# Centred down weights, a sum-of-squares norm and a reordered tail in a post-norm attention and expert kernel

**Trace summary.** The page is one execution under the profiler, slowest core; times in us unless marked ns, Lnnn a source line. Parts: engine busy times, 40 slices in busy tenths (PEclk is TensorE's granted clock), DMA queues, the critical chain, the costliest instruction groups (busy, mean ns, idle before and its releaser), DMA issues.

```text
span 63.1 us, 949 instructions; the slowest of 8 cores (58.6 to 63.1 us)
## 1 busy us (share of the span) xinstructions
PE 54.9 (87%) x286; PEld 43.4 (69%) x286; DVE 38.2 (61%) x115; ACT 30.1 (48%) x59; POOL 30.3 (48%) x49
## 2 busy tenths in 40 slices
PE   5997999999999999999999999999329999999100
PEld 1313668598999799789989999856113777889000
DVE  0002559789902998097577998958560896525830
ACT  2507544999374792424622564360891045613230
POOL 6200853999898908947990000000099944000610
PEclk9999999888888888888888888888865555888855
DMA  0399999982000000000000000000000000000022
GB/s 0 73 314 279 200 232 260 301 330 110 0 0 0 0 10 0 0 0 0 0 5 0 0 10 0 5 0 0 0 0 0 0 0 0 0 0 0 0 83 83
DMA packets 2020, 3.62 MB, mean 57 GB/s; under 512 B 224, under 2 KB 1120, under 8 KB 2016
## 3 DMA queue, kind: packets, MB, share of 16 engines
q1 hardware_dynamic: 1872, 3.47, 19.2%
q10 hardware_dynamic: 144, 0.10, 0.6%
HBM read 3.31 MB, written 0.26 MB: 57 GB/s over the span
## 4 chain that ended last, share of the span: by engine, by line
PE 67%; DMA 11%; ACT 6%; SPq 3%; POOL 3%; issue 2%; DVE 2%; POOLq 1%; ACTq 0%
DMA xn_sb<-xn 11%; PE ps L448 8%; PE ps L451 7%; PE ps L449 7%; PE ps L394 6%; PE ps L526 4%; PE ps L408 4%; PE ps L527 4%; PE ps L529 4%; PE ps L409 3%; PE ps L412 3%; POOL hs L328 2%; PE ps L500 2%; ACT prob L655 2%; PE ps L424 2%
## 5 line engine op out<-in xcount | busy, mean ns | idle before, releaser
L448 PE MATMUL ps<-x1T_hi,up_hi 128*128 128x256 f32 (+1 forms) x30 | 10.2, 341 | 0.0
L684 ACT ACTIVATE sg<-ps 128x256 f32<-128x256 f32 (+1 forms) x14 | 5.8, 414 | 8.9 <-PE ps L451 8.8
L451 PE MATMUL ps<-x1T_lo,up_hi 128*128 128x256 f32 (+1 forms) x30 | 9.8, 325 | 0.0
L449 PE MATMUL ps<-x1T_hi,up_lo 128*128 128x256 f32 (+1 forms) x30 | 9.7, 322 | 0.0
L948 DVE TENSOR_TENSOR h<-h,ps 128x512 f32<-128x512 f32 x8 | 5.1, 682 | 4.0 <-PE ps L500 4.0
L328 POOL TENSOR_TENSOR hs<-hf_sh,hs 64x512 fp32r<-64x512 f32 x1 | 1.3, 1271 | 12.3 <-ACT hs L724 12.3
L691 ACT ACTIVATE h_hi<-h 128x512 fp32r<-128x512 f32 x8 | 4.7, 624 | 4.8 <-PE ps L529 4.8
L448 PEld LDWEIGHTS ps<-x1T_hi,up_hi 128*128 128x128 f32 x30 | 6.6, 220 | 0.5 <-issue 0.3
L451 PEld LDWEIGHTS ps<-x1T_lo,up_hi 128*128 128x128 f32 x30 | 6.6, 220 | 0.2
L449 PEld LDWEIGHTS ps<-x1T_hi,up_lo 128*128 128x128 f32 x30 | 6.6, 221 | 0.0
L284 POOL TENSOR_TENSOR up_lo<-up_raw,up_hi 128x256 fp32r<-128x256 f32 (+1 forms) x9 | 6.3, 700 | 0.7
(11 more groups left out here) (128 smaller groups left out, 122.4 us busy)
## 6 DMA issues: line engine op xcount, KB each, us to landing
up_raw<-up SPq DMA_DIRECT2D x1, 576.0 KB, 9.0
dn_raw<-dn SPq DMA_DIRECT2D x1, 576.0 KB, 10.8
xT_sb<-xt SPq DMA_DIRECT2D x2, 256.0 KB, 4.4
xn_sb<-xn SPq DMA_DIRECT2D x2, 256.0 KB, 6.2
up_raw<-up SPq DMA_DIRECT2D x1, 512.0 KB, 9.8
out<-res SPq DMA_DIRECT2D x2, 128.0 KB, 1.7
const_sb<-const SPq DMA_DIRECT2D x1, 160.0 KB, 7.2
sel_raw<-sel SPq DMA_DIRECT2D x1, 128.0 KB, 10.2
```

The costliest lines, as they stand in the source:

```text
L448: pe.matmul(dst, up_hi[:, u, :], x1T_hi[:, a:e], start=True, stop=False)
L449: pe.matmul(dst, up_lo[:, u, :], x1T_hi[:, a:e], start=False, stop=False)
L451: return pe.matmul(dst, up_hi[:, u, :], x1T_lo[:, a:e], start=False, stop=True)
L684: act.activation(sg[:, n % SG_SLOTS, 0:e - a], bank(g_bank, g_col, g_col + e - a), ACT.Silu).then_inc(sg_ok, 1)
```

**Timings so far.**

| | before |
|---|---|
| median of runs | 64.98 us |
| the profiled execution's own time | 65.25 us |
| span from first to last instruction, slowest core (7) | 63.1 us |
| spans of the 8 cores | 58.6 to 63.1 us |
| busy: TensorE, VectorE, ScalarE, GpSimd | 54.9, 38.2, 30.1, 30.3 us |
| chain that ended last | TensorE 67%, DMA 11%, ScalarE 6% |
| granted TensorE clock, mean of core 7 and of core 4 | 0.798, 0.950 |

**Task.**

```python
# x: (4, 1024, 128) fp32; 16 experts, inner width 64, top 2
f = x @ W + b
a = softmax(f @ f.T + clip(|i - j|, 0, 10) * 0.01)
x = layernorm(x + a @ f)
g = sigmoid(x @ gate_w + gate_b)               # (.., 16)
v, i = top_k(g, 2);  v = v / v.sum(-1)
mlp = lambda x, wg, wu, wd: (silu(x @ wg) * (x @ wu)) @ wd
x = x + mlp(x, shared) + sum_k v_k * mlp(x, expert i_k)
x = layernorm(x)                               # (x - mean) / sqrt(var + 1e-5), no scale
```

**Change tried.** The down weights get their mean over the 128 output columns taken away on the chip (`sum_dn` on VectorE, `centre_dn` on GpSimd). The residual is the output of a norm and has mean zero, so the sum has mean zero too, and the second norm needs only a sum of squares: ScalarE squares the accumulated bank, TensorE adds the squares up against a vector of ones, and the transposed values are only scaled. The last pair is one fp32 product into the common bank. h_hi and h_lo have a slot for each of the first seven pairs (in the memory of the attention's pT), without reuse; the spread routing weights have a bank for each pair but the last. The shared expert's hs is made before silu(12) and silu(13), and its down product follows the last up product. The down products are split into a high and a low part in the list, and the order of the lists changes. Not shown below: the semaphores' names, a shorter guard against zero logits, and logits(0) one place earlier.

```diff
     NB = S // BANK
     TB = BANK // P
     SG_SLOTS = 4
-    H_SLOTS = 4
+    SPLIT_DN = QN - 1
     N_WARM = 9
     ROWS = P // (2 * E)
     assert OWN == BANK and 2 * I == P and 2 * E == 32 and HT == 2 and NB == 2
...
 
         sg = sb("sg", [P, SG_SLOTS, OWN])
         h = sb("h", [P, QN, OWN])
-        h_hi, h_lo = sb("h_hi", [P, H_SLOTS, OWN], F32R), sb("h_lo", [P, H_SLOTS, OWN], F32R)
+        h_hi, h_lo = (t[:].rearrange("p a t s -> p (a t s)")[:, 0:SPLIT_DN * OWN].rearrange("p (q s) -> p q s", q=SPLIT_DN)
+                      for t in (pT_hi, pT_lo))
         silu_load = sb("silu_load", [P, 1])
         sg_sh, hf_sh = sb("sg_sh", [I, OWN]), sb("hf_sh", [I, OWN])
         hs = sb("hs", [P, OWN], F32R)
         yT = sb("yT", [P, OWN])
-        stats2, mean_var2 = sb("stats2", [P, QT, 6]), sb("mean_var2", [P, QT, 2])
-        var_eps2, rstd2, shift2 = sb("var_eps2", [P, QT]), sb("rstd2", [P, QT]), sb("shift2", [P, QT])
+        y_sq = sb("y_sq", [P, OWN])
+        var_eps2, rstd2 = sb("var_eps2", [P, QT]), sb("rstd2", [P, QT])
         res = sb("res", [P, QT, P])
 
         ps = ctx.enter_context(nc.psum_tensor("ps", [P, 8 * BANK], F32))
...
         Z_BANK = 0
 
         M_BANK = 1
-        W_BANK = (4, 5, 1, 6, 7)
+        W_BANK = (4, 5, 1, 6, 7, 2, 3, 4)
         D_BANK = 0
         Y_BANK = (1, 6, 7, 4)
+        V_BANK = (5, 2)
 
 
 
...
         W_WAS = [max([n for n, piece in enumerate(PIECES) if b in (piece[3], piece[5])], default=None) for b in W_BANK]
-        DVE_LO = (3, 5, 6, 7)
+        DVE_LO = (1, 5, 6)
 
         def pool_lo(q):
...
                 pool.wait_ge(eps_ok, half + 1)
                 pool.tensor_tensor(rstd[:, cols], var_eps[:, cols], minus_half[:], ALU.pow).then_inc(rstd_ok, 1)
 
+            def centre_dn(n):
+
+                a, e = C_PARTS[n]
+                pool.wait_ge(dn_sum_ok, n + 1)
+                pool.tensor_scalar(dn_mean[:, a:e], dn_mean[:, a:e], 1.0 / P, None, ALU.mult).then_inc(dn_mean_ok, 1)
+                pool.wait_ge(dn_mean_ok, n + 1)
+                pool.tensor_tensor(dn_c[:, a:e, :], dn_raw[:, a:e, :], dn_mean[:, a:e].unsqueeze(2).broadcast_to([P, e - a, P]),
+                                   ALU.subtract).then_inc(dn_c_ok, 1)
+
             def split_dn(n):
 
                 a, e = DN_PARTS[n]
-                pool.tensor_copy(dn_hi[:, a:e, :], dn_raw[:, a:e, :]).then_inc(dn_hi_ok, 1)
+                pool.tensor_copy(dn_hi[:, a:e, :], dn_c[:, a:e, :]).then_inc(dn_hi_ok, 1)
                 pool.wait_ge(dn_hi_ok, n + 1)
-                pool.tensor_tensor(dn_lo[:, a:e, :], dn_raw[:, a:e, :], dn_hi[:, a:e, :].bitcast(F32),
+                pool.tensor_tensor(dn_lo[:, a:e, :], dn_c[:, a:e, :], dn_hi[:, a:e, :].bitcast(F32),
                                    ALU.subtract).then_inc(dn_lo_ok, 1)
 
             xT_low(1)
...
             split_up(7)
             split_up(8)
             pool.wait_ge(dn_in, 16)
+            root(1)
+            centre_dn(0)
+            centre_dn(1)
+            pool.wait_ge(dn_c_ok, len(C_PARTS))
             split_dn(0)
-            root(1)
             split_dn(1)
             split_dn(2)
             pool.wait_ge(hs_hi_ok, 1)
@@ -327,12 +343,10 @@
             pool.wait_ge(dn_lo_ok, len(DN_PARTS))
             pool.tensor_tensor(hs[I:P, :], hf_sh[:], hs[0:I, :].bitcast(F32), ALU.subtract).then_inc(hs_lo_ok, 1)
             pool.wait_ge(hs_lo_ok, 1)
-            for q in range(QN):
+            for q in range(SPLIT_DN):
                 if q not in DVE_LO:
                     pool.wait_ge(h_hi_ok, q + 1)
-                    if q >= H_SLOTS:
-                        pool.wait_ge(dn_ps, q - H_SLOTS + 1)
-                    pool.tensor_tensor(h_lo[:, q % H_SLOTS, :], h[:, q, :], h_hi[:, q % H_SLOTS, :].bitcast(F32),
+                    pool.tensor_tensor(h_lo[:, q, :], h[:, q, :], h_hi[:, q, :].bitcast(F32),
                                        ALU.subtract).then_inc(h_lo_ok, 1)
             for half in range(2):
                 cols = slice(half * HT, (half + 1) * HT)
...
                     pe.wait_ge(h_lo_ok, pool_lo(q))
 
-            def down(q):
-                slot = q % H_SLOTS
+            def down_high(q):
                 pe.wait_ge(dn_lo_ok, dn_part(q))
                 pe.wait_ge(h_hi_ok, q + 1)
-                pe.matmul(bank(D_BANK), dn_hi[:, q, :], h_hi[:, slot, :], start=False, stop=False)
-                pe.matmul(bank(D_BANK), dn_lo[:, q, :], h_hi[:, slot, :], start=False, stop=False)
+                pe.matmul(bank(D_BANK), dn_hi[:, q, :], h_hi[:, q, :], start=False, stop=False)
+                pe.matmul(bank(D_BANK), dn_lo[:, q, :], h_hi[:, q, :], start=False, stop=False)
+
+            def down_low(q):
                 wait_h_lo(q)
-                pe.matmul(bank(D_BANK), dn_hi[:, q, :], h_lo[:, slot, :], start=False, stop=q == QN - 2).then_inc(dn_ps, 1)
-
-            def last_down(half):
-
-                q = QN - 1
+                pe.matmul(bank(D_BANK), dn_hi[:, q, :], h_lo[:, q, :], start=False, stop=False)
+
+            def down_full(q):
+                pe.wait_ge(dn_c_ok, len(C_PARTS))
+                pe.wait_ge(h_ok, q + 1)
+                pe.matmul(bank(D_BANK), dn_c[:, q, :], h[:, q, :], start=False, stop=True).then_inc(d_ps, 1)
+
+            def sum_squares(half):
+
                 if half == 0:
                     pe.wait_ge(su_ok, N_PIECES)
                     pe.wait_ge(h_ok, QN)
-                    pe.wait_ge(hf_sh_ok, 1)
-                    pe.wait_ge(h_hi_ok, q + 1)
-                for t in range(half * HT, (half + 1) * HT):
-                    rows = slice(t * P, (t + 1) * P)
-                    pe.matmul(bank(Y_BANK[t], 0, P), h_hi[:, q % H_SLOTS, rows], dn_hi[:, q, :], start=True, stop=False)
-                    pe.matmul(bank(Y_BANK[t], 0, P), h_hi[:, q % H_SLOTS, rows], dn_lo[:, q, :], start=False, stop=False)
-
-            def last_down_low(half):
-
-                q = QN - 1
-                wait_h_lo(q)
-                for t in range(half * HT, (half + 1) * HT):
-                    pe.matmul(bank(Y_BANK[t], 0, P), h_lo[:, q % H_SLOTS, t * P:(t + 1) * P], dn_hi[:, q, :], start=False,
-                              stop=False)
+                pe.wait_ge(y_sq_ok, half + 1)
+                for j in range(HT):
+                    c = half * HALF + j * P
+                    last = pe.matmul(bank(V_BANK[half], j, j + 1), y_sq[:, c:c + P], nc.const_aps.tensor(1.0, [P, 1], F32),
+                                     start=True, stop=True)
+                last.then_inc(v_ps, 1)
 
             def transpose_y(half):
 
                 pe.wait_ge(yT_ok, half + 1)
                 for t in range(half * HT, (half + 1) * HT):
-                    pe.matmul(bank(Y_BANK[t], 0, P), yT[:, t * P:(t + 1) * P], ident[:], is_transpose=True, start=False,
-                              stop=True).then_inc(y_ps, 1)
+                    pe.transpose(bank(Y_BANK[t], 0, P), yT[:, t * P:(t + 1) * P], ident[:]).then_inc(y_ps, 1)
 
 
...
             up_of(12)
             spread_gates(0)
             spread_gates(1)
+            spread_gates(2)
             gate_of(13)
             residual()
             up_of(13)
-            spread_gates(2)
+            shared_down()
             spread_gates(3)
-            shared_down()
             spread_gates(4)
+            down_high(0)
+            down_high(1)
             spread_gates(5)
             spread_gates(6)
+            down_low(1)
+            down_low(0)
+            down_high(2)
             spread_gates(7)
-            down(0)
-            down(1)
-            down(2)
-            down(3)
-            down(4)
-            down(5)
-            down(6)
-            last_down(0)
-            last_down_low(0)
+            down_high(3)
+            down_low(2)
+            down_high(4)
+            down_high(5)
+            down_low(3)
+            down_high(6)
+            down_low(5)
+            down_low(4)
+            down_low(6)
+            down_full(7)
+            sum_squares(0)
+            sum_squares(1)
             transpose_y(0)
-            last_down(1)
-            last_down_low(1)
             transpose_y(1)
 
         @block.scalar
...
                 act.activation(sg[:, n % SG_SLOTS, 0:e - a], bank(g_bank, g_col, g_col + e - a), ACT.Silu).then_inc(sg_ok, 1)
 
             def h_high(q):
-                slot = q % H_SLOTS
                 act.wait_ge(h_ok, q + 1)
-                if q >= H_SLOTS:
-                    act.wait_ge(dn_ps, q - H_SLOTS + 1)
-                act.activation(h_hi[:, slot, :], h[:, q, :], ACT.Copy).then_inc(h_hi_ok, 1)
+                act.activation(h_hi[:, q, :], h[:, q, :], ACT.Copy).then_inc(h_hi_ok, 1)
 
             def keep_gates():
                 act.wait_ge(gT_ps, 1)
                 act.activation(gT[:], bank(Z_BANK), ACT.Copy).then_inc(gT_ok, 1)
 
-            def keep_y(half):
+            def squares(half):
+
```

(116 more changed lines are left out.)

**Predicted.** TensorE was taken to bound the kernel where the change acts, the tail being costliest. Gap 1.9, clock 2.6 and norm 0.2 us sum to 4.7 us; less 0.4 us, 64.98 - 4.3 = 60.7 us, range 59.6 to 62.5 us.

**Effect.** Change in run time: -6.0%.

The changed kernel takes 61.02 us (median of 11 runs, 60.85 to 62.39) against 64.95 us (10 runs); the ratio is 0.940, with a 95% interval of 0.936 to 0.943. The profiled execution took 60.85 us, its span is 59.1 us on the slowest core (4), and the eight spans lie between 58.6 and 59.1 us, where before they lay between 58.6 and 63.1 us.

A forecast was written before the change was run, and what follows sets the result against it.

The forecast's parts named there:

- the gap: TensorE's wait before the shared expert's down product: hs made before the last silus takes away about 1.9 us of idle time.
- the clock: Products behind the wait: if the clock stays at 0.81, 6.5 us of products shrink by a factor of 0.6, another 2.6 us.
- The 0.4 us taken off: Deduction from the 4.7 us sum, since products will sometimes overtake the weighting and the splits.
- the norm: The end behind the last product: fp32 product, squares, ones-products, power and scaling take 4.1 us instead of 4.3, gaining 0.2 us.
- Slots and banks: For h_hi, h_lo and the spread weights: they no longer hold back rounding and gates; no separate size given.
- Centring in idle time: Centring the down weights costs GpSimd some 4 us and VectorE 1.4 us, in idle time ahead of 42 us.

**Why the prediction was right.**

**The main cause is a wait of about 2 us and what it did to TensorE's clock.** Before, TensorE stood idle for 2.12 us ahead of the shared expert's down product, since that product's input was rounded only after the last silu, and behind the gap its clock was at half, so that a 512-column product took 0.43 us instead of 0.26 us. The prediction put 1.9 us to the gap and 2.6 us to the clock, and took off 0.4 us for new waits. With the input made early and nothing else changed, the kernel took 62.15 us against 64.66 us beside it. With the changed kernel's input made late again it took 67.27 us against 61.02 us. The stretch between the last up product and the last common down product shrank from 12.27 to 8.35 us, 3.9 us where 4.1 us was forecast.

**The clock is a cause of its own.** With the gap left in place and filled with eight useless products, the clock stayed at 0.81 instead of 0.50 and the kernel took 63.17 us, 1.5 us less; the stretch fell by 2.0 us. The term of 2.6 us counted cheaper products only; GpSimd's splits of 1.3 us each then held up some of them. The Trainium skill says in "TensorE: Matmul & The Clock Gate", part 1, that the default state is throttled and activity releases the throttle; the two traces agree, 0.50 behind the idle stretch and 0.81 with it filled.

**The size of the clock's term holds for the slowest core only.** The forecast read it there, where the clock was low for almost 7 us. Five of the eight cores had the same wait and a low clock for 3 to 4 us, which by the same working is worth some 1.3 us. With the changed kernel's input made late again, two cores with the same wait and a clock of 1.00 ahead of it had spans of 58.3 us, where the clock did not fall, and 63.8 us, where it was low for some 10 us. As the time is that of the slowest core, the kernel gained 3.9 us, while the cores under a mean clock of 0.87 went from a median span of 62.0 to one of 58.9 us, 3.1 us.

**The 0.4 us taken off named the wrong cost.** It stood for products that overtake the weighting and the splits. No such wait came: TensorE works through the new stretch without a gap. But the prediction counted the products alone and not their order. The change interleaves the spreading of the routing weights, products of 32 rows, with the down products of 128 rows, and each change of the number of rows (128, 64 or 32) costs about 0.22 us at a clock of 0.81: in the new chain of waits, the first product behind such a change takes 0.48 us, the next one 0.26 us. Seven changes lie in the new stretch against five in the old one. The spreading products also stand in three groups of one or two instead of groups of two and four, and one alone takes as long as two together, 0.48 us. An estimate of both: with the gap filled the old stretch took 10.26 us, of which 2.19 us were the filling and some 0.4 us waits for splits, so the old order needs about 7.7 us at 0.81; the new one took 8.35 us, some 0.7 us more. The Trainium skill says in "TensorEngine Tiling (Array Packing)", section "Tiling Modes", that changing the tiling mode drains TensorE; the trace agrees with 0.22 us at a clock of 0.81.

**The step that failed is the norm.** A gain of 0.2 us was forecast for the last stretch, from 4.3 to 4.1 us. It became longer, 4.50 to 4.74 us by the timelines. The sum had the fp32 product (1.06 us against 1.04 us forecast) and the squares (0.66 us) right, but it had no term for the transposes and let the power and a scaling end the chain. In fact VectorE copies the sum out of PSUM only after both squares, and the fp32 transposes follow the copies: 1.24 us for four, the second two behind the second copy, at a mean clock of 0.56 from 55 to 57 us, and a scaling of the last one (0.37 us) ends the chain. With the old norm put into the changed kernel it took 60.95 us, the same. So the part of the change that was the most work brought nothing.

**Slots and banks.** The prediction said that they no longer hold back rounding and gates, and gave them no price of their own. For all pairs they brought nothing: with 4 slots and 5 banks put back, cores of the same clock had spans of 55.75 us against 55.8 us. What is left between the early input alone and the whole change, 0.6 us on cores with the lower clock and some 1.0 to 1.3 us on the others, goes by elimination to the order of the lists. With the early input alone TensorE still waited 0.61 us for a bank of spread weights; in the changed kernel it does not, and did not need the extra banks for it.

**Centring in idle time** was right: its work ends before the shared product's input reaches GpSimd, which has waited 4.78 us by then. It took 2.8 us of GpSimd and 1.5 us of VectorE, where 4 and 1.4 us were forecast.

The time, 61.02 us against 60.7 us forecast, is near partly by luck. On the profiled cores the terms came out so: the gap 2.12 us (1.9 us forecast), the clock some 2.5 us (2.6 us), the cost of the new order 0.7 us (0.4 us, for waits that did not come), the norm a loss of 0.24 us (a gain of 0.2 us), and 0.37 us less ahead of the stretch, for which the forecast had nothing (44.15 to 43.78 us; the kernel with the gap filled, whose list is the old one up to there, had 43.98 us on another core, so half of it is a difference between cores). Misses of both signs nearly cancel.

**What to carry to other kernels.**

Look for idle time of TensorE followed by a fall of its granted clock, and count both: here a wait of 2.1 us was followed by almost 7 us at half the clock on the slowest core, and filling the wait with useless work was already worth 1.5 us. Look at all cores before sizing the second part, as the same wait was followed by a low clock of 3 to 7 us here, and of none to 10 us with a slightly longer wait. Cure it by order first: an operand that only waits its turn on ScalarE, behind work that isn't needed sooner, is free to move. Products with few rows that are interleaved with full ones have a price, 0.22 us for each switch here; when the order leaves a choice, keep them together. And add every transpose to the sum of a norm's chain.

**What the runs showed of the hardware.**

- **The clock of 0.81 comes to pairs of cores.** In the 71 executions on record, cores 0 and 1, 2 and 3, 4 and 5, 6 and 7 always had their mean clocks on the same side of 0.87, and in 53 of them some pairs were below it and others not. In the profile before, cores 1 and 2 of one die differ (windows; length, TensorE busy, clock, DMA share, GB/s):

```profile
28.00:40.00 12.00, 12.00 (x88) 0.81 0.01 3
```

```profile
28.00:40.00 12.00, 11.78 (x92) 1.00 0.01 3
```

  The first fence is core 1, the second core 2; 1.00 is the level of 2.4 GHz, 0.50 that of 1.2 GHz, and 0.81 lies between. The Trainium skill describes in "TensorE: Matmul & The Clock Gate", part 1, a limiter that takes a whole die to 13/16 of the clock. The figure agrees (0.81); that it is the whole die doesn't, and the measurement decides.
- **It decides a kernel's measured time.** The same changed kernel took 59.58 us in a run without such a core and 61.02 us in the median of another series, where nearly all cores had it.
- **Products of 32 rows in different row groups overlap.** Before, four of 512 columns took 0.73 us together at a clock of 0.50, where one of 128 rows takes 0.43 us.
- **The same wait is followed by low clocks of different length.** A gap of 2.10 to 2.13 us was followed by 0.50 on each of the eight cores of the kernel before, for 3 to 4 us on five and almost 7 us on three; one of 2.59 us, with the changed kernel's shared input late again, by 3 to 4 us of it on one core, by some 10 us on another at the same level, and on a third core by no fall at all. A gap of 0.61 us, with the input early in the old kernel, did not lower it on the core that was profiled as the slowest (0.81 throughout).
